# Later attentions' values projected beside the first router and kept in DRAM, and 14 tiles normalised at each attention's end

**Trace summary.** How to read it: one execution, slowest core, us unless ns; L and a number is a source line. 1 busy time by engine, 2 the same in 40 slices (tenths; PEclk the granted TensorE clock), 3 DMA queues, 4 the chain that set the end, 5 groups by cost and what they waited for, 6 DMA issues and landing times. The chain is left out here.

```text
span 2419.4 us, 42215 instructions
## 1 busy us (share of the span) xinstructions
PE 2185.0 (90%) x13432; PEld 1623.6 (67%) x13433; DVE 1234.2 (51%) x3049; ACT 1060.2 (44%) x2619; POOL 526.7 (22%) x570
## 2 busy tenths in 40 slices
PE   8997499679897999898999998999999799889998
PEld 5664398444565874466886664679999466568887
DVE  5664200479886239886335764100000477477874
ACT  2663133314586333486523663124444156554332
POOL 2000200430122530123541000220000520065443
PEclk9999699799999999999999999999999799999999
DMA  6451142200000000000005421023331643100001
GB/s 166 146 174 73 63 161 106 66 18 0 27 0 22 22 18 0 27 1 16 1 17 97 80 42 77 35 87 113 109 109 37 140 87 76 22 20 27 20 27 35
DMA packets 95235, 142.72 MB, mean 59 GB/s; under 512 B 14368, under 2 KB 81792, under 8 KB 90112
## 3 DMA queue, kind: packets, MB, share of 16 engines
q1 hardware_dynamic: 79456, 118.79, 17.4%
q0 software_dynamic: 4608, 12.59, 1.8%
q10 hardware_dynamic: 11040, 9.67, 1.4%
HBM read 76.29 MB, written 26.21 MB: 42 GB/s over the span
## 5 line engine op out<-in xcount | busy, mean ns | idle before, releaser
L1103 DVE TENSOR_REDUCE xa_mx<-ps 128x2 f32<-128x512 f32 x384 | 247.1, 686 | 71.2 <-PE ps L841 69.1
L1022 ACT ACTIVATE xn_tok<-ps 128x512 f32<-128x512 f32 x384 | 211.1, 605 | 50.7 <-PE ps L849 47.9
L2379 PE MATMUL ps<-lo_w,lp_hs 128*128 128x512 f32 x384 | 174.3, 605 | 4.5 <-ACT lp_hs L2426 2.8
L841 PE MATMUL ps<-xa_ks,xa_qs 48*128 48x256 f32 (+1 forms) x768 | 157.4, 320 | 19.6 <-DVE xa_mx L1103 9.7
L142 PE MATMUL ps<-ones 128*128 128x384 f32 (+1 forms) x400 | 147.0, 492 | 29.0 <-PEq L527 5.7
L841 PEld LDWEIGHTS ps<-xa_ks,xa_qs 48*128 48x128 f32 (+1 forms) x768 | 105.4, 190 | 92.9 <-DVE xa_mx L1103 57.7
L1668 ACT ACTIVATE xn_T<-ps,ex_b 128x128 f32<-128x128 f32 x296 | 108.7, 367 | 132.8 <-PE ps L1620 112.6
L849 PE MATMUL ps<-xa_qs,xa_ks 49*128 49x256 f32 (+1 forms) x768 | 152.6, 318 | 4.5 <-ACT xn_tok L1022 4.5
L1700 DVE TENSOR_TENSOR room<-ps,ex_b 128x256 f32 x37 | 15.7, 425 | 257.2 <-PE ps L1627 250.3
L1620 PEld LDWEIGHTS ps<-xn_T,ex_w 128*128 128x128 f32 x1184 | 139.6, 194 | 4.5 <-issue 2.6
L1620 PE MATMUL ps<-xn_T,ex_w 128*128 128x128 f32 x1184 | 139.9, 277 | 2.4 <-issue 2.4
(11 more groups left out here) (390 smaller groups left out, 4973.6 us busy)
## 6 DMA issues: line engine op xcount, KB each, us to landing
xa_ks<-xa_khl SPq DMA_DIRECT2D x144, 128.0 KB
xa_qs<-xa_qhl SPq DMA_DIRECT2D x135, 128.0 KB, 3.7
ex_w<-in_L0f_w_dram SPq DMA_DIRECT2D x16, 1024.0 KB, 7.1
ex_w<-in_L2f_w_dram SPq DMA_DIRECT2D x16, 1024.0 KB, 6.9
ex_stage<-rows_in ACTq DMA_DIRECT2D x60, 128.0 KB, 2.1
ge_w<-in_L3f_w_dram SPq DMA_DIRECT2D x16, 384.0 KB, 3.0
rows_in<-zero SPq DMA_DIRECT2D x8, 640.0 KB, 3.9
rows_out<-zero SPq DMA_DIRECT2D x8, 640.0 KB, 5.3
```

The lines of the kernel that those rows point to most:

```text
L841: ins = nc.tensor.matmul(c.ps[:, M_BANK + h % 2, qt * S:(qt + 1) * S], qs[r:r + ROWS_M, b % Q_BUFS, n, qt * P:(qt + 1) * P], ks[r:r + ROWS ...
L1022: nc.scalar.activation(pT[:, h % SLOTS].rearrange("p k q -> p (k q)"), c.ps[:, S_BANK + (HEADS * b + n) % 3], ACT.Exp).then_inc(exped.sem, 1)
L1103: nc.vector.tensor_reduce(mx[:, half, :, col], c.ps[:, M_BANK + h % 2].rearrange("p (t n) -> p t n", t=2), AX_X, ALU.max).then_inc(max_put ...
L2379: ins = nc.tensor.matmul(c.ps[:, 3 * tt + n, :], hs[:, k, tt * P:(tt + 1) * P], wqkv[:, k, n * INNER:(n + 1) * INNER], start=(k == 0), sto ...
```

**Timings so far.**

| what | value |
|---|---|
| timed median | 2425.33 us |
| the profiled execution's own time | 2422.08 us |
| its span | 2419.4 us |
| TensorE (PE) busy in the span | 2185.0 us (90%) |
| VectorE (DVE), ScalarE (ACT), GpSimd (POOL) busy | 1234.2, 1060.2, 526.7 us |
| one batch of the third attention, 1352 to 1374 us | PE 21.37, DVE 15.42, ACT 13.79 us busy of 22 |
| two transposes and one filler in the norm phase, at the low clock | 0.85 us from one tile to the next |
| normalising 12 tiles in the norm phase | 3.97 us |
| DVE idle ahead of an attention's last addition to x | 4.82, 5.22, 4.88 us |
| granted clock, 240 to 253 and 253 to 283 us | 0.53 and 0.50 |
| scatter rows: POOL, one tile to the next | 1.27 us |
| 8 matmul records with `wo` late in the first attention, at the low clock | 3.39 us |

**Computes.**

```python
def xattn(q, kv, Wq, Wk, Wv, Wo):            # 16 heads of 16
    Q, K, V = (split_heads(t) for t in (q @ Wq, kv @ Wk, kv @ Wv))
    attn = softmax(einsum('bhqd,bhkd->bhqk', Q, K) * scale, -1)
    return merge(einsum('bhqk,bhkd->bhqd', attn, V)) @ Wo

x = x + L0_xattn(layernorm(x), ctx)
x = x + L0_ffn(layernorm(x))                 # router, top 1 of 8 experts
x = x + L1_xattn(layernorm(x), ctx)
x = x + L1_ffn(layernorm(x))
x = x + L2_xattn(layernorm(x), ctx)
x = x + L2_ffn(layernorm(x))                 # router, top 2 of 8, and a shared expert
x = x + L3_xattn(layernorm(x), ctx)
x = x + L3_ffn(layernorm(x))                 # grouped router, top 4 of 16
```

**Modification.** The values of layers 2 and 3 (2 x 8 batches, "units") are projected in layer 0: six units behind the counting matmuls of the first router's block, ten at the head of the expert phase while the scatter runs. ScalarE copies each to SBUF, and two DMAs of 2 MB each store them in DRAM. Those two attentions load 256 KB of values per batch and ScalarE copies them into `xa_v` from SBUF, at the same place in its program; TensorE projects no values there. In all three attentions VectorE joins the moments of tiles 0 to 13 before it normalises the last batch's output and writes the 14 normalised tiles to `xn_tok` after it, ahead of the last addition to x. The norm phase behind them then measures and normalises only tiles 14 and 15, and has no filler at its head. Scratch tensors and signals that were unused go.

```diff
-def norm_phase(c, transposed=True, ..., late=None):
+EARLY = NT - 2
+def norm_phase(c, transposed=True, ..., late=None, done=0):
...
-    groups = BACK_GROUPS if late else NORM_GROUPS
+    groups = BACK_GROUPS if late else ((done, NT),) if done else NORM_GROUPS
...
-                c.keep_busy(3 if router else 1, 5)
+                if not done:
+                    c.keep_busy(3 if router else 1, 5)
...
-                    pe.wait_ge(*normed(t + 1))
+                    if t >= done:
+                        pe.wait_ge(*normed(t - done + 1))
...
+class EarlyValues:
+    ROUTER_SHARE = 6
...
+    def project(self, pe, lo, hi):
+        c = self.c
+        pe.wait_ge(*self.w_in(32))
+        for n in range(lo, hi):
+            pe.wait_ge(*self.put(n - 3))
+            for kt in range(2):
+                at = n % B * S + kt * P
+                for k in range(KD):
+                    ins = c.nc.tensor.matmul(c.ps[:, n % 4, kt * D:(kt + 1) * D], c.ctxT[:, k, at:at + P],
+                                             self.wv[:, n // B, k], start=(k == 0), stop=(k == KD - 1))
+            ins.then_inc(self.made.sem, 1)
+    def keep(self, act, lo, hi):
+        for n in range(lo, hi):
+            act.wait_ge(*self.made(n + 1))
+            self.c.nc.scalar.copy(self.kept[:, n].rearrange("p k d -> p (k d)"), self.c.ps[:, n % 4]
+                                  ).then_inc(self.put.sem, 1)
+    def store(self, sp):
+        for n in range(2):
+            sp.wait_ge(*self.put(B * (n + 1)))
+            sp.dma_start(self.c.dram["early_values"][n], self.kept[:, B * n:B * n + B].rearrange("p b k d -> p (b k) d")
+                         ).then_inc(self.stored.sem, 16)
...
+            def load_values(b):
+                sp.wait_ge(*v_put(b - 1))
+                sp.dma_start(held[:, b % 2], dram["early_values"][EARLY_VALUES.index(tag), :, 2 * b:2 * b + 2]
+                             ).then_inc(v_in[b % 2].sem, 16)
...
                     elif k == 5:
-                        if b + 1 < B:
+                        if masked and b + 1 < B:
                             project_values(b + 1)
...
             def put_values(b):
-                act.wait_ge(*v_proj(b + 1))
+                act.wait_ge(*(v_proj(b + 1) if masked else v_in[b % 2](16 * (b // 2 + 1))))
                 act.wait_ge(*weighed(CH * (b - 1)))
...
+            def put_early():
+                dve.wait_ge(*powered(len(GROUPS) + 1))
+                dve.wait_ge(*weighed(CH * B))
+                for t in range(EARLY):
+                    nc.vector.tensor_scalar(c.xn[:, t], c.x[:, t], mean[:, t:t + 1], rstd[:, t:t + 1],
+                                            ALU.subtract, ALU.mult)
...
+            normalise_early(measured)
             normalise_out(B - 1, 0)
             normalise_out(B - 1, 1)
+            put_early()
             add(B - 1)
             measure(B - 1)
...
@@ softmax_router, first router alone
+            if values:
+                values.project(pe, 0, values.ROUTER_SHARE)
...
+            if values:
+                values.keep(act, 0, values.ROUTER_SHARE)
...
@@ expert_phases, layer 0 alone
             sp.wait_ge(*zeroed(32 * B))
+            if values:
+                values.store(sp)
...
+            if values:
+                values.project(pe, values.ROUTER_SHARE, 2 * B)
             turn(0)
+            if values:
+                pe.wait_ge(*values.put(2 * B))
```

More of the change, by code:

```diff
@@ L66 @@
 x_rest_put first_x_rest_put w_lead_put w_rest_put h_lead_put h_rest_put k_proj k_put q_proj q_put consts_set any_key mask_rows_set wq_scaled on_turned on_put bias_added halves_joined halves_shifted stats_raised raised_put first_set
-first_made x_joined rows_summed sh_h_done sh_h_put sh_y_done sh_y_added""".split()
+first_made x_joined rows_summed sh_h_done sh_h_put sh_y_done sh_y_added ev_made ev_put""".split()
 DMA_SIGNALS = """loaded weights_in even_expert_in odd_expert_in shifted_in stored shared_in
 rows_sent scratch_zeroed even_part_in odd_part_in tile_stored quarter0_back quarter1_back quarter2_back
-quarter3_back last_back output_weights_in local_weights_in affine_in keys_sent queries_sent rows_set key_weights_in query_weights_in mask_in first_context_in context_in first_x_in x_in ident_in first_keys_in second_keys_in third_keys_in even_queries_in odd_queries_in lower_max_in
-upper_max_in lower_max_sent upper_max_sent router_in tile_in""".split()
+quarter3_back last_back output_weights_in local_weights_in affine_in even_values_in odd_values_in rows_set key_weights_in query_weights_in mask_in first_context_in context_in first_x_in x_in ident_in first_keys_in second_keys_in third_keys_in even_queries_in odd_queries_in lower_max_in
+upper_max_in ev_in ev_stored router_in tile_in""".split()
 START = 8
@@ L216, in join, with norm_phase @@
         return nc.vector.tensor_tensor(total, scaled, square, ALU.add)
-def norm_phase(c, transposed=True, fetch=None, router=None, divide=None, turned_room=None, late=None):
+EARLY = NT - 2
+def norm_phase(c, transposed=True, fetch=None, router=None, divide=None, turned_room=None, late=None, done=0):
     nc, ctx = c.nc, ExitStack()
@@ L290, in _ @@
             if divide:
-                pool.wait_ge(*normed(NT))
+                pool.wait_ge(*normed(NT - done))
                 divide.rest(pool)
@@ L350, in norm_phase @@
     stepped.spent(count[0])
-    for sgn, n in ((variance, len(groups)), (powered, len(groups)), (normed, NT)):
+    for sgn, n in ((variance, len(groups)), (powered, len(groups)), (normed, NT - done)):
         sgn.spent(n)
@@ L493, with __init__, fetch, finish @@
 Late = namedtuple("Late", "gather combine spent")
+EARLY_VALUES = ("L2x_", "L3x_")
+class EarlyValues:
+    ROUTER_SHARE = 6
+    def __init__(self, c, ctx):
+        self.c = c
+        self.wv = c.sb("ev_w", [P, 2, KD, D], ctx=ctx)
+        self.kept = c.sb("ev_v", [P, 2 * B, 2, D], ctx=ctx)
+        self.w_in, self.made, self.put, self.stored = (c.sig("ev_" + n) for n in ("in", "made", "put", "stored"))
+    def fetch(self, sp):
+        for n, tag in enumerate(EARLY_VALUES):
+            sp.dma_start(self.wv[:, n], self.c.dram[tag + "wv"]).then_inc(self.w_in.sem, 16)
+    def project(self, pe, lo, hi):
[19 more added lines that the diff above has]
+                         ).then_inc(self.stored.sem, 16)
+    def finish(self, sp):
+        sp.wait_ge(*self.stored(32))
+    def spent(self):
+        self.w_in.spent(32)
+        self.made.spent(2 * B)
+        self.put.spent(2 * B)
+        self.stored.spent(32)
 def xattn_phase(c, tag, masked=False, scale=0.25, biased=False, scale_in=False, room=None):
@@ L526, in xattn_phase @@
     K_LOADS = 6 + 2 * masked
+    v_in = [c.sig("even_values_in"), c.sig("odd_values_in")]
     with ctx:
@@ L551, in xattn_phase @@
             anyk, mbias = sb("anyk", [P, B]), sb("mbias", [1, T], F32R)
-        n_loads, n_query_loads, SCALES = 2 + biased, 1 + 2 * scale_in, 1 + scale_in
+        n_loads, n_query_loads, SCALES = 1 + masked + biased, 1 + 2 * scale_in, 1 + scale_in
         S_BANK, M_BANK, O_BANK, Y_BANK, W_BANK = 0, 3, 5, 6, 7
@@ L613, in turn_rows @@
                 pe.wait_ge(*k_rest(b + 2))
+            elif not masked:
+                pe.wait_ge(*k_rest(b + 1))
+                if b == 2:
+                    pe.wait_ge(*q_rest(2))
             elif b < 3:
@@ L629, in project_keys @@
                 pe.wait_ge(*q_rest(b))
-            if b == 2 and not ahead:
+            if b == 2 and masked:
                 pe.wait_ge(*v_put(1))
-                if masked:
-                    pe.wait_ge(*ctx_in[1](16))
+                pe.wait_ge(*ctx_in[1](16))
             for ch in range(KD):
@@ L738, in xattn_phase @@
                         find_moments, scale_queries, rest_keys, normalise_rows, rest_queries, kw_in, scaled)
-        wv, wo = (sb(n, [P, KD, D]) for n in ("wv", "wo"))
+        wo = sb("wo", [P, KD, D])
+        wv = sb("wv", [P, KD, D]) if masked else None
+        held = None if masked else sb("held_values", [P, 2, 2, D])
         bo = sb("bo", [P, 1, D]) if biased else None
@@ L780, in _ @@
                 pool.wait_ge(*bias_added(B))
-            pool.wait_ge(*powered(len(GROUPS)))
+            pool.wait_ge(*variance(len(GROUPS) + 1))
+            nc.gpsimd.tensor_tensor(rstd[:, 0:EARLY], var[:, 0:EARLY], c.half[:, 1, 0:EARLY], ALU.pow
+                                    ).then_inc(powered.sem, 1)
+            pool.wait_ge(*powered(len(GROUPS) + 1))
             pool.wait_ge(*mstep(2))
@@ L792, in _ @@
                 sp.dma_start(c.x[:, lo:hi], dram["x"][:, lo:hi]).then_inc(x_in[1].sem, 16)
-            sp.dma_start(wv[:], dram[tag + "wv"]).then_inc(loaded.sem, 16)
+                sp.dma_start(wv[:], dram[tag + "wv"]).then_inc(loaded.sem, 16)
+            else:
+                load_values(0)
+                load_values(1)
             if biased:
@@ L815, in _ @@
             for b in range(B):
+                if not masked and b + 2 < B:
```

(59 more changed lines are left out.)

**Estimate beforehand.** The prediction took TensorE to bound the kernel nearly everywhere, with other limits at the three changed places. Its terms, -6 - 3 + 6 + 1 = -2 us, gave 2423.5 us, range 2413 to 2430 us.

**Outcome.** The edit cost 1.1% of the run time.

| | before | after |
|---|---|---|
| timed median | 2425.37 us (5 runs, 2424.93 to 2429.21) | 2453.8 us (5 runs, 2443.66 to 2457.16) |
| ratio to before | | 1.0114, 95% interval 1.0092 to 1.0136 |
| profiled execution, its own time | 2422.08 us | 2453.8 us |
| its span | 2419.4 us | 2452.0 us |

What follows compares the result with a forecast made beforehand.

Steps and rivals of the forecast that it cites:

- Norm phases: Start of the three norm phases: with 14 tiles ready, first logits after about 4 us, some 2 us saved each, -6 us.
- Attentions: Third and fourth attention: freed 1.8 us a batch mostly becomes waiting for ScalarE; about 1.5 us gained per attention, -3 us.
- First router: Layer 0 router block: six projections behind the count end near 258 us, so scatter and first expert tile start later, +6 us.
- Stores beside the scatter: Layer 0 expert phase: two 2 MB stores share the DMA engines with the scatter and first tiles, +1 us.
- The strongest way to the other side: First router: stores slow the scatter, clock stays low for all six projections (20 us instead of 13); 8 us more, 2431 us.

**Why the prediction was wrong.**

The forecast was no clear change (2423.5 us, range 2413 to 2430; the terms of its sum give 2423.3); the kernel took 2453.8 us for 2425.37 before, a ratio of 1.0114 (1.0092 to 1.0136).

The main cause is TensorE's clock in the third and fourth attention. Before, the projection of a batch's values filled 1.8 us in which TensorE would otherwise have waited for ScalarE. Without it TensorE pauses there, the granted clock drops from the full level (2.4 GHz) to the half one (1.2 GHz), and the matmuls behind it, which bound the rest of the batch (TensorE was busy 144.2 us of 150 in the steady part before), run at half speed: for 7 us in the batch looked at, for 3 to 10 us in others. In the third attention the clock fell eleven times, against twice before the change. The mean clock of the third attention went from 0.96 to 0.85 and its time from 210.4 to 230.6 us; the fourth went from 0.93 to 0.86 and from 192.3 to 197.6. Two runs show that it is the missing matmuls and not the new loads. With matmuls of the same size put back in the same place, their result unused and the values still loaded from DRAM, the ratio to before was 1.0012 and the attentions took 213.0 and 190.0 us, both at a clock of 0.95. With the projection left out of the kernel before, with no new load, they took 224.0 and 202.9 us, at 0.88 and 0.83. Which pause in a batch brings the clock down was not separated: in the batch looked at, the fall came behind a wait of 0.46 us for the exponentials and ahead of most of the wait for the output copy.

Step by step:

- **Norm phases, some 2 us saved in each of three by normalising 14 tiles early: right in sum.** From the first phase's start to the first logits it is 4.0 us for 5.9, and the 14 tiles cost VectorE 4.60 us inside its wait for the last output, which left 0.69 us of idle time. With the early tiles and the norm phase without fillers alone, and all values projected where they were, the three stages that begin with a norm phase were shorter by 3.5, 1.3 and 1.0 us, 5.8 for the 6 forecast. The kernel then took 2412.26 us against 2422.34, which is 10 us less; where the other 4 come from is not shown.
- **Attentions, the freed time becomes a wait for ScalarE: right in the main, and the conclusion from it wrong.** The wait of the output product's weight load for ScalarE's copy grew from 0.26 to 1.09 us in a batch, and TensorE's idle time in the third attention from 14.6 to 24.7 us. The forecast took such a wait to be free, and added a gain of 1.5 us an attention in the lead-in and the first batch, -3 us in all. Instead the two attentions lost 20.2 and 5.3 us. This is the step that failed: it put nothing for the clock, and left out that the removed matmuls kept it up. In the third attention TensorE was busy 10 us longer with 64 matmul records fewer. In the lead-in, too, nothing was left where the first projection had stood, and the clock, at 1.00 before the change from 1274 to 1418 us, went to 0.78 and then 0.50 there:

```profile
1301.00:1307.00 6.00, 5.00 (x17) 2.54 (x18) 4.10 (x7) 0.00 (x0) 0.77 (x1) 0.78 0.42 56
1307.00:1313.00 6.00, 5.84 (x18) 3.96 (x16) 3.23 (x6) 0.36 (x1) 1.26 (x1) 0.50 0.00 1
```

- **First router, +6 us from six batches' values projected inside its block: right.** They ran from 244.5 to 258.2 us, ScalarE's last copy included, and the scatter of the tokens began 6.0 us late. With two of them in the block in place of six it began 6.2 us sooner; the median fell by 3.7 us.
- **Stores beside the scatter, +1 us: too small.** The first expert tile came 27.2 us after the scatter's start for 24.5, so +2.7. It went back to 24.6 us when the early values were left out altogether. The two stores of 2 MB start inside that stretch, at 263.07 and 277 us, over which the DMA engines move 222 GB/s; whether the stores alone make the delay was not tried.
- **The strongest way to the other side** was put at 2431 us, with a low clock for all six projections in the router's block. They took 13.1 us of TensorE, as forecast; the low clock that cost the time was in the attentions.

The Trainium skill, page TensorE: Matmul & The Clock Gate, section HAM oscillation — how this bites in real kernels, tells of a kernel in which DMA waits between bursts of matmuls bring the engine back to the low clock again and again, so that each burst starts cold. The traces here agree in kind: in windows of 6 us across the third attention after the change, most batches have at least one with a mean clock below 0.8. The waits here were for ScalarE and VectorE and short, none of a matmul over 1.0 us in the steady part; in the 1.5 us ahead of the fall at 1399.9 us TensorE worked 1.04 us.

The Trainium skill, page DMA: Bandwidth & Descriptors, section Issuing engines are not separate DMA queues, says that DMAs started by the scalar, sync or GpSimd engine run on the same 16 DMA engines and interleave. The 27.2 us for 24.5 with SyncE's stores beside GpSimd's scatter fit that, though no run here took away or moved the stores alone.

What stays open: why the third attention lost 20 us and the fourth 5 with the change, while with the projection left out of the kernel before it was 13.6 and 10.6. The two traces have the falls at different places: eleven in the third attention and five in the fourth with the change, seven and ten with the projection left out. In the fourth attention the clock was at 0.50 for the first 24 us with the change, and at 0.62 before it. That the sums over the two attentions are close (25.5 and 24.2 us) rests on one execution of each, and the second was the slowest of its five. Nor is a pause the whole account: the one fall in the steady part of the third attention before the change, at 1418.5 us, came with TensorE busy 1.46 of the 1.5 us ahead of it.

**What to carry to other kernels.**

Work taken from a TensorE that is about to wait for another engine is not free to remove: if that wait ends at the same time as before, the gain is zero, and the pause can halve the clock of the matmuls behind it, as it did here. Before moving matmuls away, look at what ends the next wait, and put a stand-in in their place as the first experiment; here it was worth 25 us. And a block that ends for all engines together is lengthened by whatever its idle engine is given beyond the longest chain: the six projections put into the router's block made the scatter behind it start 6 us later.

**What the runs showed of the hardware that was not expected.**

- A TensorE that is busy nearly all the time by the profile still lost its clock: in the third attention after the change it was busy 205.9 of 230.6 us, with no wait of a matmul over 1.0 us in the steady part, and had a mean clock of 0.85. Before it was busy 195.8 of 210.4 us at 0.96.
- Doing less took longer: 128 matmul records out of the two attentions, with no DMA added, made them 24.2 us slower in the profiled execution, the slowest of five.
- Executions of one kernel differed in time as in clock: of the five with the change, the fastest (2443.66 and 2446.03 us) had a mean granted clock of 0.949 and 0.950 over the whole span, the slowest (2457.16 and 2457.01 us) 0.942. A higher clock does not mean less spread: ten executions with the stand-in matmuls, at 0.958 to 0.964, lay between 2421.23 and 2433.93 us.
